# Where the gate's logits come from: turned heads and x1 in place of the turned x2, with gaps scaled by the root

## The chip, the cores and the metric

One Trainium2 chip, one of its cores. The core has five engines that run their own instruction streams: TensorE (PE in the profile, with its weight loads as PEld), VectorE (DVE), ScalarE (ACT), GpSimd (POOL) and SyncE (SP), which only issues DMAs here. The metric is the device time of one execution in microseconds; of several runs the median is taken.

## The reference, cut to what matters

A decoder layer on x of 8 batches x 256 rows x 128 features:

```python
x = layernorm(x + mixer(x))                    # state space mixer; its result is called x1
x = layernorm(x + cross_attention(x, ctx))     # 16 heads of 8 features, softmax over 256 rows; x2
#   cross_attention ends with: out @ Wo.T + bo
x = layernorm(x + ffn(x))
def ffn(inputs):
    gate_logits = inputs @ gate_kernel                         # 128 -> 8 experts
    weights, selected_experts = top_k(gate_logits, 2)
    weights = softmax(weights, axis=-1)                        # of two numbers: only their gap counts
    ...                                                        # sort the rows by expert
    intermediate = silu(h @ w0[e]) * (h @ w1[e])               # 128 -> 512
    layer_3 = intermediate @ wo[e]                             # 512 -> 128
    # out[row] = weights[0] * layer_3[first expert] + weights[1] * layer_3[second]
```

Layernorm has no weights of its own here: x2 = (r2 - mean) * root, r2 = x1 + heads @ Wo.T + bo, root = (variance + 1e-5)^-0.5.

## The kernel before, in words

**Stages.** A front stage normalizes, projects and makes keys and values. The middle is one program in steps, numbered from below zero to 80, written out by `middle_order` (L194 on): in each step the scores and exponentials of a pair of heads of one batch (64 such pair steps, 8 per batch, with the maxima 13 steps ahead of them), the weighing of values, and, at lags to the batch's last pair step, the work after attention (table `AFTER`, for the last two batches `SOONER`) and the mixer (`LAGS`, `TILE_LAGS`). The mixer of all batches runs early in the middle, that of batch b ending in the stage `query`, which makes the turned x1 into queries. Last comes the expert stage: 39 slot tiles of 128 rows, each gathered by an indirect DMA, multiplied with its expert's weights, and scattered.

**What sets the order.** Every engine walks the same list of steps and takes from it the stages that it has a part in, so an engine's queue holds its instructions in the list's order, whatever is ready. Waits are semaphores, written `q.wait_ge(s["name"], count)`: the engine stands until `name` was raised so often. `Bank` objects hold back TensorE until a bank of results in PSUM has been read. Nothing is scheduled at run time.

**The stages after attention, for a batch b of two tiles of 128 rows (before):**

- `evacuate` (VectorE copies weighed values to avT, L1107), `divide` in two halves (TensorE turns them back, L812; VectorE divides by the sums of the softmax, L1113, L1116, into o_sb).
- `turn_heads`: TensorE transposes o_sb (L820), ScalarE copies the result to oT (L1434).
- `out_project`: TensorE oT x Wo (L828); VectorE adds the residual x1 + bo that GpSimd made (cT, L1584), giving r2 (L1124), and takes its statistics (L1128, L1131); GpSimd makes the root from them (L1574, L1577), a multiply-add and a power.
- `x2_norm`: VectorE (r2 - mean) * root, two instructions (L1137). x2 lies in the buffer x_in.
- `split_x2`: TensorE transposes x2 (L836), ScalarE copies it to x2T, a half of cT (L1439); SyncE writes x2 to DRAM.
- `gate_top`: TensorE x2T x gate, 8 columns for each tile (L844); VectorE copies the logits (L1142), takes the two largest and their places (L1145, L1148), subtracts them (the gap, into row_src, L1151) and converts the places to float (topf, L1153).
- `choose`: one-hot rows of the chosen experts (L1158, L1162).
- `rank_chosen`: TensorE counts the rows ahead in each expert (L854 to L857), VectorE reads the counts and works out each row's place (L1168 to L1175).
- `place_chosen`: VectorE makes place_u, the address in a table (L1206); GpSimd writes row numbers and gaps to that table in DRAM by four indirect DMAs (L1595). For the last batch there is no time for that: `place_last` sets up selection matrices on VectorE (L1196 to L1198) and TensorE multiplies them (L867) in `slots_of_experts`, where the table is completed and the slots of the expert stage follow from it.

From step 38 on GpSimd and ScalarE also split the experts' weights, 24 pieces, one in a step (`split_weights`, ScalarE makes the head, GpSimd the rest in one instruction of 128x512, L1607); SyncE loads the weights into a ring of four buffers (`load_weights`), and a load waits in SyncE's queue behind what was written ahead of it.

Products on fp32 run in two passes, so an instruction in the listing stands twice in the trace.

## Time and profile before

| | us |
|---|---|
| three runs | 477.04, 477.2, 482.98 (median 477.2) |
| the profiled execution | 475.6 |
| its span, first to last instruction | 474.2 |
| busy: TensorE / its weight loads | 365.8 (77%) / 251.8 (53%) |
| busy: VectorE | 311.4 (66%) |
| busy: ScalarE / GpSimd | 232.9 (49%) / 241.4 (51%) |
| granted TensorE clock, mean | 0.753 |

No engine is busy all the time; the share by engine of the chain that ended last is PE 58%, DVE 25%, POOL 5%, and 12% others. The granted clock is 1.00 at 2.4 GHz and 0.50 at 1.2 GHz; values between are means over a stretch. Read the chain first for the lines that appear in it, then the timeline of the engine that is named, which gives for each instruction its start, its duration and in brackets the idle time before it with what ended that. A DMA's row on GpSimd is the time of its issue on that engine, not of the transfer.

### The profile page before, as it was taken

To read this page: it belongs to the slowest core of one execution; us is meant where nothing else is said; L and a number is where in the kernel's file an instruction comes from. 1 tells how busy PE (TensorE), PEld (TensorE's weight loads), DVE (VectorE), ACT (ScalarE), POOL (GpSimd) and SP (SyncE) were. 2 spreads that over 40 slices of the span, in tenths; PEclk is the share of its full clock that TensorE was granted. 3 is DMA by queue.
4 is the path that set the end of the run, shared out by engine and by line. 5 is a ranking of instruction groups with operands and counts; after the bars stand their busy time and mean duration, and the time that the engine had idled before them with its cause. 6 is when DMAs were issued, how large, how long until landed. Compare 5 with 4: busy or idle time off the path is not lost.

```text
span 474.2 us, 7878 instructions
## 1 busy us (share of the span) xinstructions
PE 365.8 (77%) x2489; PEld 251.8 (53%) x2489; DVE 311.4 (66%) x794; ACT 232.9 (49%) x455; POOL 241.4 (51%) x305
## 2 busy tenths in 40 slices
PE   2997788897887788879757695944699999999900
PEld 1665466564444354434323343434589999999800
DVE  3647344677679887898998737337266666666635
ACT  2775544232566645464637374400256656666504
POOL 3731676633335522523656657360747676764416
PEclk9999555555589978795867555556599999999955
DMA  8832315414504120415224232001101111111052
GB/s 283 310 120 69 107 30 166 145 61 109 146 27 144 56 83 26 112 53 176 62 67 126 67 105 68 13 14 44 50 30 52 46 51 46 51 46 35 29 188 88
DMA packets 40183, 41.47 MB, mean 87 GB/s; under 512 B 4912, under 2 KB 33904, under 8 KB 40144
## 3 DMA queue, kind: packets, MB, share of 16 engines
q1 hardware_dynamic: 35888, 34.13, 23.5%
q0 software_dynamic: 3392, 5.23, 4.2%
q10 hardware_dynamic: 864, 1.61, 0.9%
q8 instruction: 22, 0.36, 0.3%
q14 instruction: 17, 0.14, 0.1%
HBM read 26.98 MB, written 13.71 MB: 86 GB/s over the span
## 4 chain that ended last, share of the span: by engine, by line
PE 58%; DVE 25%; POOL 5%; issue 5%; DMA 3%; ACT 3%; SPq 0%; DVEq 0%; POOLq 0%; ACTq 0%
PE banks L897 12%; DVE nm L1091 7%; PE banks L801 6%; PE banks L921 5%; PE banks L753 4%; PE banks L701 4%; PE banks L909 4%; DVE topf L1153 4%; PE banks L721 3%; PE banks L624 2%; PE banks L922 2%; PE banks L812 2%; PE banks L844 2%; PE banks L744 2%; PE banks L736 1%
## 5 line engine op out<-in xcount | busy, mean ns | idle before, releaser
L1421 ACT ACTIVATE probs_all<-banks 128x1024 f32<-128x1024 f32 x64 | 65.5, 1023 | 64.9 <-PE banks L753 64.2
L1091 DVE TENSOR_REDUCE nm<-banks 128x4 f32<-128x1024 f32 x64 | 78.0, 1218 | 13.8 <-PE banks L744 13.0
L897 PE MATMUL banks<-w_split,scores_in 128*128 x234 | 65.7, 418 | 0.7 <-DVE scores_in L1264 0.7
L753 PE MATMUL banks<-scores_in 32*128 32x256 f32 x256 | 41.8, 411 | 18.3 <-DVE nm L1091 16.6
L1620 POOL DMA_INDIRECT y_dram<-avT,scatter_u x39 | 38.3, 983 | 33.1 <-DVE avT L1270 32.8
L801 PE MATMUL banks<-probs_all,vals 128*9 128x256 f32 x512 | 53.6, 501 | 2.0 <-DVE avT L1107 1.6
L1613 POOL DMA_INDIRECT scores_in<-x_dram,gather_i x39 | 37.8, 969 | 25.1 <-DVE scatter_u L1238 13.5
L897 PEld LDWEIGHTS banks<-w_split,scores_in 128*128 128x128 f32 x234 | 42.7, 196 | 8.2 <-issue 1.2
L1252 DVE TENSOR_TENSOR ctx_in<-ctx_in,banks 128x512 f32<-128x512 f32 x39 | 26.8, 688 | 30.7 <-ACT ctx_in L1466 30.7
L744 PE MATMUL banks<-scores_in 32*128 32x256 f32 x256 | 41.8, 412 | 5.0 <-DVE nm L1091 4.8
L753 PEld LDWEIGHTS banks<-scores_in 32*128 32x128 f32 x256 | 26.0, 245 | 36.5 <-DVE nm L1091 25.6
L1607 POOL TENSOR_TENSOR w_split<-ctx_in,w_split 128x512 fp32r<-128x512 f32 x24 | 30.2, 1269 | 28.2 <-ACT w_split L1450 28.1
L1466 ACT ACTIVATE ctx_in<-banks 128x512 f32<-128x512 f32 x39 | 23.4, 599 | 34.1 <-PE banks L897 34.1
L921 PE MATMUL banks<-w_split,scores_in 128*128 x156 | 38.4, 324 | 0.4 <-issue 0.4
L922 PE MATMUL banks<-w_split,scores_in 128*128 x156 | 34.7, 223 | 0.0
L1595 POOL DMA_INDIRECT table_dram<-row_src,place_u x28 | 27.7, 990 | 13.3 <-DVE place_u L1206 6.8
L1258 DVE TENSOR_TENSOR scores_in<-banks,scores_in 128x512 fp32r<-128x512 f32 x39 | 26.9, 691 | 9.1 <-ACT scores_in L1472 9.1
L744 PEld LDWEIGHTS banks<-scores_in 32*128 32x128 f32 x256 | 25.7, 245 | 10.0 <-DVE nm L1091 8.6
L921 PEld LDWEIGHTS banks<-w_split,scores_in 128*128 128x128 f32 x156 | 29.4, 188 | 2.5 <-issue 1.1
L922 PEld LDWEIGHTS banks<-w_split,scores_in 128*128 128x128 f32 x156 | 29.7, 191 | 1.4
L1554 POOL TENSOR_TENSOR y<-y,proj 128x256 f32<-128x256 f32 x16 | 14.4, 902 | 30.3 <-DVE y L1055 30.3
L701 PEld LDWEIGHTS banks<-xdt,ctx_in 128*128 128x128 f32 x128 | 23.9, 279 | 6.4 <-issue 3.6
(224 smaller groups left out, 791.6 us busy)
## 6 DMA issues: line engine op xcount, KB each, us to landing
scores_in<-k_dram SPq DMA_DIRECT2D x32, 128.0 KB, 2.8
scores_in<-q_dram SPq DMA_DIRECT2D x32, 128.0 KB, 3.1
ctx_in<-in_L_ffn_w SPq DMA_DIRECT2D x16, 256.0 KB, 2.7
cs_wide<-cs_dram SPq DMA_DIRECT2D x14, 256.0 KB, 3.8
k_dram<-split_qk SPq DMA_DIRECT2D x8, 256.0 KB, 2.5
q_dram<-split_qk SPq DMA_DIRECT2D x8, 256.0 KB, 2.2
ctx_in<-in_L_ffn_wo SPq DMA_DIRECT2D x8, 256.0 KB, 2.8
x_in<-in_x SPq DMA_DIRECT2D x4, 256.0 KB, 5.3
```

The lines of the kernel that those rows point to most:

```text
L701: m = TE.matmul(Y_SUMS[:, h * HP:(h + 1) * HP], decay[:, r, h, :], xdt[:, ring, h, :], start=True, stop=True)
L744: return TE.matmul(maxima_of(n)[:, i * BANK + k * S:i * BANK + (k + 1) * S], queries[rows_j, ring, r, k * P:(k + 1) * P], keys[rows_j, rin ...
L753: return TE.matmul(EXPS[:, i * BANK + k * S:i * BANK + (k + 1) * S], keys[rows_j, ring, r, k * P:(k + 1) * P], queries[rows_j, ring, r, :] ...
L801: m = TE.matmul(AV[32 * j:32 * j + HD + 1, r % 2 * S:(r % 2 + 1) * S], vals[:, TPS * b + k, GR * j + r, :], probs(2 * quad + j // 2)[:, j ...
L897: m = TE.matmul(bank(2 * slot + j), xT[:, i % XT, xh, :], all_weights[:, c + j * FF:][:, bass.ds(expert_at[i], FF)], start=n == 0, stop=n ...
L921: TE.matmul(yb[:, 0:2 * D], hsT[:, slot, 0, c * P:(c + 1) * P], w, start=c == 0, stop=False)
L922: m = TE.matmul(yb[:, 0:D], hsT[:, slot, 1, c * P:(c + 1) * P], all_weights[:, W_OUT + 2 * c * D:][:, bass.ds(expert_at[i], D)], start=Fal ...
L1091: V.tensor_reduce(most, maxima_of(n).rearrange("p (j k q) -> p j k q", j=2, k=TPS), AX_X, ALU.max, negate=True).then_inc(s["nmax"], 1)
L1421: C.activation(probs(n).rearrange("p j k q -> p (j k q)"), EXPS, ACT.Exp, scale=SCALE).then_inc(s["probs"], 1)
L1607: G.tensor_tensor(rest, raw, head.bitcast(F32), ALU.subtract).then_inc(s["w_lo"], 1)
L1613: G.indirect_dma_start(xg[:, i % XG, :], None, x2_dram[:, :], bass.IndirectOffsetOnAxis(ap=gather_i[:, i:i + 1].bitcast(U32), axis=0)).the ...
L1620: G.indirect_dma_start(y_dram[:, :], bass.IndirectOffsetOnAxis(ap=scatter_u[:, i:i + 1], axis=0), y_slot[:, i % Y_RING, :], None).then_inc ...
```

## The change

Since x2 is a normalization of r2 = x1 + heads Wo^T + bo, its product with the gate is root * (r2 x centred gate), with the gate's columns freed of their mean (the mean of r2 drops out). The changed kernel adds this up from two parts: x1 x centred gate + bo x centred gate, made in the mixer's `query`, and heads x (Wo^T x centred gate), made from the turned heads. The two largest are the same without the root, which is positive; the gap is multiplied by it.

- Two new stages in the early middle: `turn_gate` (step -26) transposes Wo and bo and makes the gate's column means; `gate_heads` (step -24) multiplies them with the centred gate into gate_o and gate_b.
- `query(b)` gets two products of 8 columns and an addition on VectorE into x1_gate.
- `gate_top` multiplies oT with gate_o and needs no x2; `split_x2` is gone from TensorE and ScalarE. SyncE's write of x2 goes to its stage `x2_norm`, one step earlier.
- New stage `gaps`: two scalings on VectorE after the root, in place of one subtraction in `gate_top`. The root's buffer is doubled, and GpSimd's root of batch b now waits for the gaps of batch b-1.
- Ranking and placing (with their four DMAs) go from lag 15 to 13, `gaps` with them; the lags of the last two batches are set anew, with logits, choice and output product in the step behind the turned heads.
- For the last batch the row numbers are selected first, then the slots counted, and the gaps are selected in `place_gaps` after x2.

```diff
 AFTER = (
-    (lambda b: (("rank_chosen", b), ("place_chosen", b)), 15),
+    (lambda b: (("rank_chosen", b), ("place_chosen", b)) + ((("gaps", b),) if b < B - 1 else ()), 13),
+    (lambda b: (("x2_norm", b),) + ((("gaps", b), ("place_gaps", b)) if b == B - 1 else ()), 7),
     (lambda b: (("gate_top", b), ("choose", b)), 9),
-    (whole("split_x2"), 8),
-    (whole("x2_norm"), 7),
...
-SOONER = (10, 9, 7, 6, 5, 4, 3, 2, 0)
+SOONER = (7, 7, 5, 5, 4, 3, 2, 0)
...
             def query(b):
                 mix_bank.wait()
                 q.wait_ge(s["x1T"], b + 1)
+                q.wait_ge(s["steps_v"], CENTRED)
+                for k in range(TPS):
+                    TE.matmul(MIX[:, k * NE:(k + 1) * NE], x1T[:, k * P:(k + 1) * P], gate_c[:, :], start=True, stop=True)
                 TE.matmul(MIX[:, S:2 * S], wq[:, :], x1T[:, :], start=True, stop=True).then_inc(s["q_mm"], 1)
-                mix_bank.freed_at(s["split_lo"], B + b + 1)
+                mix_bank.freed_at(s["x1_gate"], b + 1)
...
+            def gate_top(b):
+                freed(b).wait()
+                q.wait_ge(s["oT"], b + 1)
+                q.wait_ge(s["steps_v"], GATE_SET)
+                for k in range(TPS):
+                    m = TE.matmul(follow_up(b)[:, S + k * NE:S + (k + 1) * NE], oT[:, k * P:(k + 1) * P], gate_o[:, :], start=True, stop=True)
+                m.then_inc(s["gate_mm"], 1)
+                freed(b).freed_at(s["logit"], b + 1)
...
-            def split_x2(b):
-                q.wait_ge(s["x2"], TPS * b + 2)
-                freed(b).wait()
-                for k in range(TPS):
-                    m = TE.transpose(follow_up(b)[:, k * P:(k + 1) * P], x2[:, TPS * b + k, :], ident)
...
+                q.wait_ge(s["steps_v"], GATE_SET)
+                V.tensor_tensor(x1_gate[:, b], MIX[:, 0:TPS * NE].rearrange("p (k e) -> p k e", e=NE),
+                                gate_b[:, :].unsqueeze(1).to_broadcast([P, TPS, NE]), ALU.add).then_inc(s["x1_gate"], 1)
...
+            def gaps(b):
+                q.wait_ge(s["ln2"], b + 1)
+                q.wait_ge(s["consts_g"], ROWS_SET)
+                for k in range(TPS):
+                    V.tensor_scalar(row_src[:, b, :, k, 1], top[:, k, 1:2].to_broadcast([P, TOPK]), top[:, k, 0:1], rs2[:, b % 2, k:k + 1],
+                                    ALU.subtract, ALU.mult).then_inc(s["gap"], 1)
...
             def gate_top(b):
                 q.wait_ge(s["gate_mm"], b + 1)
-                V.tensor_copy(logit[:, :, :].rearrange("p t e -> p (t e)"), follow_up(b)[:, 0:TPS * NE]).then_inc(s["logit"], 1)
+                q.wait_ge(s["x1_gate"], b + 1)
+                V.tensor_tensor(logit[:, :, :], follow_up(b)[:, S:S + TPS * NE].rearrange("p (k e) -> p k e", e=NE), x1_gate[:, b],
+                                ALU.add).then_inc(s["logit"], 1)
...
                 q.wait_ge(s["x2"], TPS * b)
-                G.tensor_tensor(rs2[:, :], mv2[:, :, 1], minus_half[:, 0:TPS], ALU.pow).then_inc(s["ln2"], 1)
+                q.wait_ge(s["gap"], TPS * (b - 1))
+                G.tensor_tensor(rs2[:, b % 2, :], mv2[:, :, 1], minus_half[:, 0:TPS], ALU.pow).then_inc(s["ln2"], 1)
```

How instructions stand in the queues, at three places. GpSimd, the stretch in which the places of batch 2 are written and the root of batch 3 is made (mv and rs are the root, w_split the weights, table_dram the four DMAs, cT the residual of the next batch); before:

```order
L1607 TENSOR_TENSOR w_split<-ctx_in,w_split 128x512
L1574 TENSOR_SCALAR mv<-mv 128x2
L1577 TENSOR_TENSOR rs<-mv,minus_half 128x2
L1607 TENSOR_TENSOR w_split<-ctx_in,w_split 128x512
L1595 DMA table_dram<-row_src,place_u 16384x8 x4
L1607 TENSOR_TENSOR w_split<-ctx_in,w_split 128x4x128
L1584 TENSOR_TENSOR cT<-x,rest 128x256
L1607 TENSOR_TENSOR w_split<-ctx_in,w_split 128x512 x2
```

GpSimd, the same stretch of the changed kernel:

```order
L1642 DMA table_dram<-row_src,place_u 16384x8 x4
L1654 TENSOR_TENSOR w_split<-ctx_in,w_split 128x512
L1620 TENSOR_SCALAR mv<-mv 128x2
L1624 TENSOR_TENSOR rs<-mv,minus_half 128x2
L1654 TENSOR_TENSOR w_split<-ctx_in,w_split 128x512
L1654 TENSOR_TENSOR w_split<-ctx_in,w_split 128x4x128
L1631 TENSOR_TENSOR cT<-x,rest 128x256
L1654 TENSOR_TENSOR w_split<-ctx_in,w_split 128x512 x2
```

The four DMAs stood behind the root and one split; now they stand ahead of both.

VectorE, from the place numbers of batch 2 to the logits of batch 3 (nm are the maxima of scores, r_oT is r2, x_in is x2); before:

```order
L1206 SCALAR_TENSOR_TENSOR place_u<-topf,place 128x4
L1137 TENSOR_SCALAR x_in<-r_oT,mv,rs 128x128 x2
L1091 TENSOR_REDUCE nm<-banks 128x2x2
L1107 COPY avT<-banks 128x512
L1091 TENSOR_REDUCE nm<-banks 128x2x2
L1098 CAST nm_parts<-nm 128x8x4
L1100 TENSOR_TENSOR nm_parts<-nm,nm_parts 128x8x4
L1142 COPY logit<-banks 128x16
L1145 MAX top<-logit 128x8 x2
L1148 MAX_INDEX topi<-top,logit 128x8 x2
L1151 TENSOR_TENSOR row_src<-top 128x4
L1153 CAST topf<-topi 128x16
```

VectorE, the same place of the changed kernel:

```order
L1262 SCALAR_TENSOR_TENSOR place_u<-topf,place 128x4
L1180 TENSOR_SCALAR row_src<-top,rs 128x2 x2
L1127 TENSOR_REDUCE nm<-banks 128x2x2
L1160 TENSOR_TENSOR r_oT<-banks,cT 128x256
L1164 BN_STATS st<-r_oT 128x6 x2
L1167 BN_AGGR mv<-st 128x2 x2
L1127 TENSOR_REDUCE nm<-banks 128x2x2
L1173 TENSOR_SCALAR x_in<-r_oT,mv,rs 128x128 x2
L1127 TENSOR_REDUCE nm<-banks 128x2x2
L1143 COPY avT<-banks 128x512
L1127 TENSOR_REDUCE nm<-banks 128x2x2
L1134 CAST nm_parts<-nm 128x8x4
```

The place numbers stood directly ahead of x2 and behind its statistics; now the gaps, the residual with its statistics and two maxima stand between the place numbers and x2.

TensorE, from the last batch's turning back (first is the unit matrix, rest holds weights) to its ranking; before:

```order
L812 MATMUL banks<-first,avT 128x128 x8
L820 MATMUL banks<-first,o_sb 128x128 x2
L828 MATMUL banks<-rest,r_oT 128x128 x2
L836 MATMUL banks<-first,x_in 128x128 x2
L844 MATMUL banks<-rest,cT 128x8 x2
L855 MATMUL banks<-chosen,before_b 128x8
```

TensorE, the same place of the changed kernel:

```order
L824 MATMUL banks<-first,avT 128x128 x8
L832 MATMUL banks<-first,o_sb 128x128 x2
L856 MATMUL banks<-gate_o,r_oT 128x8 x2
L864 MATMUL banks<-rest,r_oT 128x128 x2
L875 MATMUL banks<-chosen,before_b 128x8
```

The product that makes the logits stood behind two transposes of x2; now it is the first that reads the turned heads (r_oT holds them too), ahead of the output product.

## Rows read from the trace of the kernel before

**Rows 1.** The page: the chain that ended last, by line, share of the span.

```profile
PE banks L897 12%; DVE nm L1091 7%; PE banks L801 6%; PE banks L921 5%; PE banks L753 4%; PE banks L701 4%; PE banks L909 4%; DVE topf L1153 4%; PE banks L721 3%; PE banks L624 2%; PE banks L922 2%; PE banks L812 2%; PE banks L844 2%; PE banks L744 2%; PE banks L736 1%
```

**Rows 2.** Timeline (start, duration in us; idle before, releaser), VectorE and GpSimd, 236 to 244.

```profile
236.60 1.29 POOL L1607 TENSOR_TENSOR w_split<-ctx_in,w_split 128x512 fp32r<-128x512 f32 x1
236.69 1.27 DVE L1151 TENSOR_TENSOR row_src<-top 128x4 f32<-128x4 f32 x1
237.82 0.74 POOL L1584 TENSOR_TENSOR cT<-x,rest 128x256 f32<-128x256 f32 x1
237.89 5.60 DVE L1153 CAST topf<-topi 128x16 f32<-128x16 uint32 x1
238.52 4.93 POOL L1607 TENSOR_TENSOR w_split<-ctx_in,w_split 128x512 fp32r<-128x512 f32 x4
```

**Rows 3.** Timeline of TensorE, transposes of x2 and turning back of heads.

```profile
232.04 0.44 PE L836 MATMUL banks<-first,x_in 128*128 128x128 f32 x2 [1.66 <-DVE x_in L1137]
...
245.67 1.12 PE L812 MATMUL banks<-first,avT 128*128 128x128 f32 x4 [5.46 <-DVE o_sb L1116]
...
295.66 1.12 PE L812 MATMUL banks<-first,avT 128*128 128x128 f32 x4 [4.75 <-DVE o_sb L1116]
```

**Rows 4.** Timeline of TensorE, the mixer at 60 to 73 and one gate product.

```profile
59.93 1.11 PE L711 MATMUL banks<-first,y 128*128 128x128 f32 x4 [2.19 <-POOL y L1554]
...
73.08 1.09 PE L711 MATMUL banks<-first,y 128*128 128x128 f32 x4 [1.18 <-DVE split_qk L1082]
...
234.75 1.02 PE L844 MATMUL banks<-rest,cT 128*128 128x8 f32 x4
```

**Rows 5.** Windows: us; busy PE, PEld, DVE, ACT, POOL; granted clock; DMA share; GB/s.

```profile
116.00:120.00 4.00, 4.00 (x16) 2.58 (x16) 1.60 (x2) 1.62 (x3) 0.00 (x0) 0.50 0.26 86
156.00:160.00 4.00, 2.36 (x36) 1.24 (x36) 3.36 (x5) 2.83 (x8) 1.79 (x3) 1.00 0.05 12
196.00:200.00 4.00, 4.00 (x30) 2.60 (x31) 3.58 (x16) 1.62 (x2) 2.66 (x4) 0.58 0.02 2
```

**Rows 6.** Timeline of VectorE and GpSimd, 227 to 236.

```profile
227.41 0.42 DVE L1124 TENSOR_TENSOR r_oT<-banks,cT 128x256 f32<-128x256 f32 x1
...
228.55 1.19 DVE L1091 TENSOR_REDUCE nm<-banks 128x4 f32<-128x1024 f32 x1
...
228.72 0.19 POOL L1574 TENSOR_SCALAR mv<-mv 128x2 f32<-128x2 f32 x1 [0.82 <-DVE mv L1131]
229.00 0.72 POOL L1577 TENSOR_TENSOR rs<-mv,minus_half 128x2 f32<-128x2 f32 x1
...
229.94 1.09 DVE L1172 TENSOR_TENSOR picked<-choice,rank 128x32 f32<-128x32 f32 x1
...
231.73 1.05 POOL L1595 DMA_INDIRECT table_dram<-row_src,place_u  x1 [0.76 <-DVE place_u L1206]
...
235.62 0.96 POOL L1595 DMA_INDIRECT table_dram<-row_src,place_u  x1 [0.30 <-issue]
```

**Rows 7.** Timeline of VectorE and GpSimd around 80.

```profile
80.14 0.61 POOL L1541 TENSOR_TENSOR xdt<-proj,dts 128x256 f32<-128x256 f32 x1
80.20 1.20 DVE L1076 TENSOR_SCALAR x<-r,mv,rs 128x128 f32<-128x128 f32 x2 [1.10 <-POOL rs L1570]
80.71 0.61 POOL L1543 TENSOR_TENSOR skip<-proj,rest 128x256 f32<-128x256 f32 x1
```

**Rows 8.** Timeline, all engines, the last batch after attention, 309 to 330.

```profile
309.52 1.95 PE L812 MATMUL banks<-first,avT 128*128 128x128 f32 x8
...
312.87 0.38 ACT L1434 ACTIVATE r_oT<-banks 128x256 f32<-128x256 f32 x1 [6.78 <-PE banks L820]
...
320.78 0.17 DVE L1142 COPY logit<-banks 128x16 f32<-128x16 f32 x1 [2.27 <-PE banks L844]
...
322.81 0.17 DVE L1168 TENSOR_TENSOR rank<-banks,count 128x16 f32<-128x16 f32 x1 [0.39 <-PE banks L857]
...
329.34 0.60 DVE L1228 TENSOR_TENSOR x<-probs_all,banks 128x256 f32<-128x256 f32 x1
```

More of the change, by code:

```diff
@@ L402, in build @@
         yT = w_in[:, 0:TPS * 2 * P].rearrange("p (k c l) -> p k c l", k=TPS, c=2)
-        x2T = cT[:, 1, :]
+        woT, boT = (cT[:, 1, i * P:(i + 1) * P] for i in range(2))
         x2 = x_in
@@ L865, in slots_of_experts @@
                     q.wait_ge(s["steps_v"], LAST_ROWS + i)
-                    for c, row in enumerate((at_row, gap_row)):
-                        m = TE.matmul(bank(c)[:, 0:P], at_tile[:, i, :], row[:, i, :], start=i == 0, stop=i == TOPK * TPS - 1)
-                m.then_inc(s["steps_pe"], 1)
+                    TE.matmul(bank(0)[:, 0:P], at_tile[:, i, :], at_row[:, i, :], start=i == 0, stop=i == TOPK * TPS - 1)
                 q.wait_ge(s["steps_v"], USED)
                 TE.matmul(bank(5)[:, 0:1], before_b[:, :], used_b[:, :], start=True, stop=True).then_inc(s["steps_pe"], 1)
+                for i in range(TOPK * TPS):
+                    q.wait_ge(s["steps_v"], LAST_GAPS + i)
+                    m = TE.matmul(bank(1)[:, 0:P], at_tile[:, i, :], gap_row[:, i, :], start=i == 0, stop=i == TOPK * TPS - 1)
+                m.then_inc(s["steps_pe"], 1)
                 q.wait_ge(s["steps_v"], TABLE_SET)
@@ L1196, in place_last, with place_gaps @@
                     own.step(V.tensor_scalar(at_tile[:, i, :], column, numbers[:, i:i + 1], None, ALU.is_equal))
-                    own.step(V.tensor_scalar(at_row[:, i, :], column, at[:, i:i + 1], row_src[:, b, k, tile, 0:1], ALU.is_equal, ALU.mult))
+                    V.tensor_scalar(at_row[:, i, :], column, at[:, i:i + 1], row_src[:, b, k, tile, 0:1],
+                                    ALU.is_equal, ALU.mult).then_inc(s["steps_v"], 1)
+                q.wait_ge(s["counted"], B)
+                own.step(V.tensor_tensor(of_row[:, :], count[:, :], of_expert, ALU.mult))
+                own.settle()
+                own.step(V.tensor_reduce(rows_of[:, :], of_row[:, :], AX_X, ALU.add))
+                own.settle()
+                for u in (used, used_b):
+                    V.tensor_tensor(u[:, :], rows_of[:, :], limit, ALU.is_gt).then_inc(s["steps_v"], 1)
+            def place_gaps(b):
+                at = place_at[:, 1]
+                q.wait_ge(s["gap"], TPS * B)
+                for i in range(TOPK * TPS):
+                    k, tile = divmod(i, TPS)
                     V.tensor_scalar(gap_row[:, i, :], column, at[:, i:i + 1], row_src[:, b, k, tile, 1:2],
@@ L1211, in slots_of_experts @@
             def slots_of_experts():
-                q.wait_ge(s["counted"], B)
-                own.step(V.tensor_tensor(of_row[:, :], count[:, :], of_expert, ALU.mult))
-                own.settle()
-                own.step(V.tensor_reduce(rows_of[:, :], of_row[:, :], AX_X, ALU.add))
-                own.settle()
-                for u in (used, used_b):
-                    V.tensor_tensor(u[:, :], rows_of[:, :], limit, ALU.is_gt).then_inc(s["steps_v"], 1)
                 q.wait_ge(s["steps_pe"], USED_MM)
```

80 lines of the change are left out of this document (49 added, 31 removed).

## The prediction, made before the changed kernel was run

> **What bounds the kernel now.** I read the page first, then the chain of waits, then the timelines of the engines around the places that the change touches. In the chain the reader is to see one line that does not belong there: a conversion of 16 numbers per row, the line named topf, holds 4% of the span [rows 1]. The timeline shows why [rows 2]: VectorE starts it at 237.89 us and ends it 5.60 us later, at the moment when GpSimd has finished a stretch of one addition and four weight splits without a gap (238.52 + 4.93 = 243.45). The small subtraction ahead of it waits 1.27 us in the same way. TensorE pays: its next transposes start after 5.46 us of idleness there, and after 4.75 us at the last of three such places, batches 3, 4 and 5 [rows 3]. GpSimd has that stretch of work because four indirect DMAs (from 231.73 to 235.62 + 0.96, so 4.85 us) held its queue up [rows 6]. Two more stretches matter. From 60 to 128 us TensorE runs at 1.2 GHz and the chain lies on it [rows 4, 5]. And after attention the last batch goes through one serial chain to the expert stage [rows 8].
>
> **The change, part by part.**
>
> *Query step of the mixer.* Each of the eight batches gets two more products of 8 columns. The nearest row is the old gate product of the same shape: 1.02 us from first to last at 1.2 GHz, about 0.95 where it follows other work [rows 4]. Batches 0 to 3 lie where the clock is 0.50 [rows 5], and there L736 is on the path: L711 waits until VectorE has emptied the bank (1.18 us at 73.08) [rows 4]. So 4 x 0.95 = 3.8 us, and 0.2 for each of those four for the new addition that empties the bank later: 0.8. Batches 4 to 7 lie where the clock is 1.00 and VectorE is busy 3.36 of 4 us [rows 5]; the products hide behind its maxima, the addition does not: 4 x 0.2 = 0.8. The turned weights (two transposes, then a product, then two products of 8 columns) cost 2.2 us of TensorE once by the same row; the first part falls into the 2.19 us that TensorE waits before 59.93 [rows 4], the second does not: 0.9. Sum **+6.3**, between 2.5 (two of the four hidden behind maxima) and 8.
>
> *GpSimd's queue.* Ranking, and with it the four DMAs of batch b-1, moves two steps ahead: it now stands in front of the root of batch b instead of behind it. VectorE's normalization of x2 needs this root. From the place numbers on, GpSimd needs 0.3 to start, 4.85 for the DMAs, 1.27 for one weight split and 1.0 for the root (its two instructions, 228.72 to 229.72 before): 7.4 us [rows 2, 6]. VectorE has in the meantime two maxima (1.2 each) and the residual with its statistics (227.41 to 228.55, 1.14): 3.5 us. So VectorE stands **4 us** in front of x2 for batches 3, 4 and 5. Behind it in its queue are the next maxima, which release TensorE's scores, and the evacuation, which releases the weighing; TensorE can run on for about two steps.
>
> When the root is out, GpSimd goes straight on with splits, and x2 is two operations of the kind that GpSimd keeps out. How long? Rows from earlier show this kind of operation against two GpSimd instructions in a row [rows 7]: two of them started at 80.20, and both were done at 81.40, 0.08 after the second GpSimd instruction, so the first went through between the two. By this, x2 waits for two splits, 2.5 us less its own 0.3: 2.2. By the conversion of [rows 2] it waits for the whole stretch, 5.5. I take 2.2, because the operation is the same.
>
> In return the conversion finds a queue that has been worked off: the stretch after the root is root, split, split, addition, split, and the next weights are asked for by SyncE only behind the wait for x2, which now stands one step earlier in its queue; their 2.7 us of landing leave GpSimd idle when the conversion comes. Removed: 5.4 + 1.1, and 0.9 that the product in the ranking lost to a split [rows 2, 6]. Added: 4.1 + 2.2 and 0.1. So **-1.1** for each of batches 3 and 4. For batch 5 there are no maxima left, TensorE sets the pace, and it no longer stops at the transposes of x2, for which it waited 1.66 us at 232.04 [rows 3]: -1.8. Batches 1 and 2 have the same order without the split: at most 2.8 each, less what the mixer gives VectorE to do; I take +1.3 for the two. Sum **-2.7**.
>
> The Trainium skill, page "SBUF — State Buffer", section "SBUF: two separate sides", says that of a VectorE operation of this kind and a GpSimd operation, whichever starts first holds the shared ports for its whole instruction and the other is blocked. By that sentence the conversion would have been free at the end of the addition, 238.56; the trace has 243.49, so its rule is borne out by [rows 7] and not by [rows 2].
>
> *Work that hides.* The two transposes of x2 and ScalarE's copy go; their 1.1 us per batch lay beside VectorE's work, except as counted above. The wait for VectorE's count between ranking and turned heads, now in one step, costs TensorE at most 1 us per batch, which it would spend waiting for maxima. Two scaled gaps in place of one subtraction: 0.2 us per batch, in the 4 us above. If the cover of maxima were gone, these would cost some 3 us.
>
> *The end.* The last gate product now needs only the turned heads. Before, 7.53 us passed from their copy (313.25) to the logits (320.78) [rows 8]; now 1.1: the product's 1.02 [rows 4] and a start. Heads come 0.6 later: the evacuation of batch 7 stands behind the gaps and x2 of batch 6, whose root stands behind the DMAs of batch 5; I put ranking 5 at 301 (an estimate: its new step is the last one with weighing ahead of it), its places 1.0 later, the DMAs' end 0.3 + 4.85 after that, at 307.2, the root's at 308.2; gaps, x2 and the copy take it to 310.1, where before the turning began at 309.52 [rows 8]. Between choice and ranking (2.03 us before, 320.78 to 322.81) the residual's 1.14 now stands in VectorE's queue, and partly covers TensorE's turn: +0.8. What follows to the table's sum at 329.34 keeps its 6.5 us: fewer selections ahead of the slots, but x2, gaps and gap rows between. The DMAs of batch 6 end at about 314 and the table is back in time; x2 reaches DRAM some 2 us before the first gather. Sum -7.53 + 1.1 + 0.6 + 0.8 = **-5.0**, between -2 and -7.
>
> **The sum.** +6.3 - 2.7 - 5.0 = -1.4. The profiled execution took 475.6 us (span 474.2, 1.4 around it), so 474.2; the median of the runs is 1.6 higher, 477.2, so **475.8**.
>
> **The rivals.**
>
> *x2 waits for the whole stretch of splits* (the other side). For: the three conversions, and it is the same GpSimd work. Against: [rows 7]. It costs 3.3 more at each of three batches, some of it given back because SyncE's loads come later: +8.5, so 484. It decides from the first split after the root on.
>
> *The conversion still meets a full queue.* The root's wait is added, but GpSimd has not worked off its splits when the choice of batch 3 comes; then nothing is removed. For: in eight steps GpSimd has 8 splits, 4 DMAs, an addition and a root, 17 us, in a stretch of about 25. Against: the loads behind x2. Three times 5.5 comes back: 492.
>
> *The products in the mixer are hidden anyway.* For: TensorE also waits for maxima from 92 us on. Against: the chain there names TensorE. 3.8 less: 472.
>
> *The clock stays up.* Where TensorE waited for x2, the granted clock fell afterwards; in 196 to 200 us it was 0.58 with TensorE busy all 4 us, while VectorE had 0.4 us free [rows 5]. With no wait of TensorE on x2 it could stay at 2.4 GHz, worth at most what VectorE leaves free, some 1.4 us in each of four stretches: 470. Against: VectorE still stands in front of x2, and TensorE behind it.
>
> **How the numbers follow.** Forecast 0.43 (its own range 472 to 480); whole stretch 0.20; full queue 0.12; hidden products 0.13; clock 0.12. Two per cent, about what a measurement of this kernel can tell from no change, is 9.5 us: below 467.7 lie the clock case together with hidden products and the end at its better bound, 0.14; above 486.7 the full queue and the whole stretch with the mixer at its upper bound, 0.18; within, 0.68. The range 467 to 488 leaves out the full queue and the fast corner.
>
> **What would show it.** In the changed profile: idle time of VectorE before x2 of about 4 us for batches 3 to 5, ended by GpSimd's root; x2 operations of 1.2 us each (5 if the stretch counts); the conversion under 1.5 us; TensorE's first score some 3 us later than before; the last logits about 1.1 us after the turned heads, and the first gather 5 us nearer to the end of attention. The prediction is wrong if the conversion keeps its 5.6 us, if VectorE finds the root ready, or if the mixer does not grow.

## The result, and the profile after

| | before | changed |
|---|---|---|
| median of ten executions each, us | 478.18 (475.31 to 482.98) | 483.37 (481.29 to 490.57) |
| profiled execution / its span, us | 475.6 / 474.2 | 483.15 / 481.8 |
| busy PE / DVE / ACT / POOL, us | 365.8 / 311.4 / 232.9 / 241.4 | 370.5 / 299.4 / 230.1 / 241.3 |
| granted TensorE clock, mean | 0.753 | 0.755 |

The ratio is 1.0111, interval 1.0061 to 1.0161: slower by some 5 us, where the prediction said 475.8, a little faster than before. (Executions of one kernel spread by over 1.5% with the mean granted clock, the kernel before in one series from 475.06 at 0.748 to 483.0 at 0.728, and ratios are formed without the disturbed ones, so a ratio and a quotient of medians can differ.)

Where the 7.6 us between the two profiled spans arise is read from marks that both traces have: the 1st, 14th, 38th and 62nd exponential of the scores on ScalarE, the last turning back of heads, the first gather. Timelines of the kernel before, then of the changed one, ScalarE and GpSimd:

```profile
120.83 1.02 ACT L1421 ACTIVATE probs_all<-banks 128x1024 f32<-128x1024 f32 x1 [2.13 <-PE banks L753]
...
154.98 1.02 ACT L1421 ACTIVATE probs_all<-banks 128x1024 f32<-128x1024 f32 x1 [1.25 <-PE banks L753]
...
222.79 1.02 ACT L1421 ACTIVATE probs_all<-banks 128x1024 f32<-128x1024 f32 x1 [1.72 <-PE banks L753]
...
297.55 1.02 ACT L1421 ACTIVATE probs_all<-banks 128x1024 f32<-128x1024 f32 x1 [5.21 <-PE banks L753]
...
331.36 1.05 POOL L1613 DMA_INDIRECT scores_in<-x_dram,gather_i  x1 [13.49 <-DVE scatter_u L1238]
```

```profile
125.62 1.02 ACT L1471 ACTIVATE probs_all<-banks 128x1024 f32<-128x1024 f32 x1 [2.13 <-PE banks L765]
...
162.28 1.02 ACT L1471 ACTIVATE probs_all<-banks 128x1024 f32<-128x1024 f32 x1 [1.25 <-PE banks L765]
...
233.72 1.02 ACT L1471 ACTIVATE probs_all<-banks 128x1024 f32<-128x1024 f32 x1 [0.71 <-PE banks L765]
...
307.09 1.02 ACT L1471 ACTIVATE probs_all<-banks 128x1024 f32<-128x1024 f32 x1 [1.20 <-PE banks L765]
...
338.54 1.05 POOL L1660 DMA_INDIRECT scores_in<-x_dram,gather_i  x1 [9.64 <-DVE scatter_u L1287]
```

With the turning back of the last heads (309.52 in [rows 8], 320.23 below) the differences of these marks, each less the one ahead of it, give a ledger against the prediction's own terms:

| stretch | predicted, us | measured, us |
|---|---|---|
| start to 14th exponential (queries of batches 0 to 4) | +5.7 (6.3 less 3 x 0.2) | +7.3 |
| to the 38th (batches 0 to 2 behind attention) | +1.9 (1.3 and 3 x 0.2) | +3.6 |
| to the 62nd (batches 3 to 5) | -4.0 | -1.4 |
| to the last turning back of heads | +0.6 | +1.2 |
| to the first gather | -5.6 | -3.5 |
| to the end | 0 | +0.4 |
| sum | -1.4 | +7.6 |

Every stretch came out later than forecast. The rows compare one trace with one trace, and the first row is in part the clock and not the mixer (see the order alone, below).

**Batch 3, answering to [rows 2, 3, 6].** VectorE, GpSimd and TensorE of the changed kernel:

```profile
238.64 1.05 POOL L1642 DMA_INDIRECT table_dram<-row_src,place_u  x1 [14.31 <-DVE row_src L1180]
...
242.53 0.96 POOL L1642 DMA_INDIRECT table_dram<-row_src,place_u  x1 [0.30 <-issue]
243.51 1.28 POOL L1654 TENSOR_TENSOR w_split<-ctx_in,w_split 128x512 fp32r<-128x512 f32 x1
...
245.15 0.72 POOL L1624 TENSOR_TENSOR rs<-mv,minus_half 128x2 f32<-128x2 f32 x1
245.86 2.47 POOL L1654 TENSOR_TENSOR w_split<-ctx_in,w_split 128x512 fp32r<-128x512 f32 x2
```

```profile
239.13 0.42 DVE L1160 TENSOR_TENSOR r_oT<-banks,cT 128x256 f32<-128x256 f32 x1
...
245.90 2.51 DVE L1173 TENSOR_SCALAR x_in<-r_oT,mv,rs 128x128 f32<-128x128 f32 x2 [4.43 <-POOL rs L1624]
...
253.13 0.59 DVE L1195 CAST topf<-topi 128x16 f32<-128x16 uint32 x1
```

```profile
226.46 1.04 PE L813 MATMUL banks<-probs_all,vals 128*9 128x256 f32 x8 [3.33 <-DVE avT L1143]
...
250.20 1.04 PE L813 MATMUL banks<-probs_all,vals 128*9 128x256 f32 x8 [6.80 <-DVE avT L1143]
```

The residual is done at 239.55, but the root stands behind four DMAs and a split: VectorE waits 4.43 us (4.67 and 4.16 for batches 4 and 5). The two instructions of x2 then take 2.51 us, each as long as one split. The conversion of 5.60 us in [rows 2] is down to 0.59. But TensorE's stall is not gone: it has moved from the turning back (5.46 us) to the weighing (6.80 us), which waits for the evacuation behind x2. In the chain that ended last (the page, by line), the conversion's 4% have made way for 4% of GpSimd's DMAs:

```profile
PE banks L919 12%; DVE nm L1127 6%; PE banks L943 5%; PE banks L813 5%; POOL table_dram L1642 4%; PE banks L765 4%; PE banks L710 4%; PE banks L931 4%; PE banks L633 3%; PE banks L824 3%; PE banks L730 2%; PE banks L944 2%; DVE x_in L1173 2%; PE banks L756 2%; PE banks L720 2%
```

**The mixer, answering to [rows 4].** TensorE of the changed kernel, the mixer's transposes (L720) and the new products (L747):

```profile
60.80 1.12 PE L720 MATMUL banks<-first,y 128*128 128x128 f32 x4 [1.34 <-POOL y L1600]
...
71.92 1.02 PE L747 MATMUL banks<-gate_c,x1T 128*128 128x8 f32 x4 [0.47 <-ACT x1T L1452]
...
75.24 1.08 PE L720 MATMUL banks<-first,y 128*128 128x128 f32 x4 [1.26 <-DVE x_gate L1107]
...
144.22 1.02 PE L747 MATMUL banks<-gate_c,x1T 128*128 128x8 f32 x4
```

From one L720 to the next it takes 14.44 us; before 13.15 (59.93 to 73.08). Part of that is the second piece of the turned weights; the next two batches were 0.93 longer each. The product at 144.22 ran at half clock, in microseconds in which the kernel before had the full one. Windows of the changed kernel, and one of the kernel before (columns as in [rows 5]):

```profile
138.00:142.00 4.00, 3.43 (x36) 1.12 (x36) 4.00 (x5) 3.07 (x6) 3.25 (x5) 0.76 0.08 14
142.00:146.00 4.00, 3.56 (x23) 1.99 (x22) 1.69 (x2) 1.41 (x2) 0.00 (x0) 0.50 0.27 66
```

```profile
142.00:146.00 4.00, 2.75 (x37) 1.21 (x36) 3.61 (x6) 2.32 (x4) 2.25 (x3) 1.00 0.59 183
```

**The end, answering to [rows 8].** All engines and SyncE's queue, changed kernel:

```profile
320.23 1.97 PE L824 MATMUL banks<-first,avT 128*128 128x128 f32 x8 [2.91 <-DVE avT L1143]
...
323.59 0.38 ACT L1485 ACTIVATE r_oT<-banks 128x256 f32<-128x256 f32 x1 [8.57 <-PE banks L832]
...
325.09 0.17 DVE L1186 TENSOR_TENSOR logit<-banks,x_gate 128x16 f32<-128x16 f32 x1 [2.28 <-PE banks L856]
...
327.74 0.14 DVE L1210 TENSOR_TENSOR rank<-banks,count 128x16 f32<-128x16 f32 x1
...
336.27 0.61 DVE L1277 TENSOR_TENSOR x<-probs_all,banks 128x256 f32<-128x256 f32 x1 [2.27 <-DMA probs_all<-table_dram]
```

```profile
319.60 12.81 SPq L565 DMA_DIRECT2D x_dram<-x_in  x2
332.52 0.36 SPq L591 DMA_DIRECT2D probs_all<-table_dram  x1
```

Copy to logits: 323.97 to 325.09, 1.1 us as forecast. Logits to ranking: 2.65 (forecast 2.03 + 0.8). Ranking to the table's sum: 8.53, forecast 6.5. The sum waits 2.27 us for the table: SyncE issues the table's read at 332.52, behind the last write of x2, which is now made after the choice.

### The profile page after: what moved, and what is told of

It reads as the page before. It is cut to its first block, busy times and chain, and to the rows that moved or that the text cites. A ratio compares the mean times of both kernels' runs of the same rounds, so it can differ in the third digit from the quotient of the medians.

```text
span 481.8 us, 7932 instructions
## 1 busy us (share of the span) xinstructions
PE 370.5 (77%) x2513; PEld 258.4 (54%) x2513; DVE 299.4 (62%) x814; ACT 230.1 (48%) x447; POOL 241.3 (50%) x305
## 4 chain that ended last, share of the span: by engine, by line
PE 59%; DVE 17%; POOL 10%; issue 8%; DMA 3%; ACT 2%; SPq 0%; DVEq 0%; POOLq 0%; ACTq 0%
PE banks L919 12%; DVE nm L1127 6%; PE banks L943 5%; PE banks L813 5%; POOL table_dram L1642 4%; PE banks L765 4%; PE banks L710 4%; PE banks L931 4%; PE banks L633 3%; PE banks L824 3%; PE banks L730 2%; PE banks L944 2%; DVE x_in L1173 2%; PE banks L756 2%; PE banks L720 2%
## 5 line engine op out<-in xcount | busy, mean ns | idle before, releaser
L813 PE MATMUL banks<-probs_all,vals 128*9 128x256 f32 x512 | 52.5, 491 | 22.2 <-DVE avT L1143 21.4
L765 PE MATMUL banks<-scores_in 32*128 32x256 f32 x256 | 40.5, 400 | 21.2 <-DVE nm L1127 16.6
L765 PEld LDWEIGHTS banks<-scores_in 32*128 32x128 f32 x256 | 25.1, 237 | 43.6 <-DVE nm L1127 26.4
L1660 POOL DMA_INDIRECT scores_in<-x_dram,gather_i x39 | 37.8, 969 | 21.2 <-issue 11.6
L756 PE MATMUL banks<-scores_in 32*128 32x256 f32 x256 | 40.5, 401 | 4.5 <-DVE nm L1127 4.5
L756 PEld LDWEIGHTS banks<-scores_in 32*128 32x128 f32 x256 | 24.8, 237 | 9.4 <-DVE nm L1127 8.1
L710 PEld LDWEIGHTS banks<-xdt,ctx_in 128*128 128x128 f32 x128 | 24.9, 289 | 6.8 <-issue 3.9
```

The costliest lines, as they stand in the source:

```text
L710: m = TE.matmul(Y_SUMS[:, h * HP:(h + 1) * HP], decay[:, r, h, :], xdt[:, ring, h, :], start=True, stop=True)
L756: return TE.matmul(maxima_of(n)[:, i * BANK + k * S:i * BANK + (k + 1) * S], queries[rows_j, ring, r, k * P:(k + 1) * P], keys[rows_j, rin ...
L765: return TE.matmul(EXPS[:, i * BANK + k * S:i * BANK + (k + 1) * S], keys[rows_j, ring, r, k * P:(k + 1) * P], queries[rows_j, ring, r, :] ...
L813: m = TE.matmul(AV[32 * j:32 * j + HD + 1, r % 2 * S:(r % 2 + 1) * S], vals[:, TPS * b + k, GR * j + r, :], probs(2 * quad + j // 2)[:, j ...
L1660: G.indirect_dma_start(xg[:, i % XG, :], None, x2_dram[:, :], bass.IndirectOffsetOnAxis(ap=gather_i[:, i:i + 1].bitcast(U32), axis=0)).the ...
```

## The experiments

Times are medians; "late" and "early" are the lags 15 and 13 of ranking and places. Ratios are to the kernel before, run on the same chip. The runs come from several series, in which the kernel before had medians from 475.7 to 478.2 us, so across series the ratios compare and the medians do not.

**The mixer's products.** Left out (the logits then lack the part of x1 and rows go to other experts, so only the time is read):

```diff
             def query(b):
-                for k in range(TPS):
-                    TE.matmul(MIX[:, k * NE:(k + 1) * NE], x1T[:, k * P:(k + 1) * P], gate_c[:, :], start=True, stop=True)
```

> The changed kernel with the two 8-column products of x1 left out of the query step (the addition on VectorE stays and reads what the bank holds, so the logits lack the part of x1 and rows go to other experts). Theory A: these products lie on TensorE's path and move the whole middle: about 1 us in each of batches 0 to 3, and the 2.5 us more by which batch 4's mixer was late because TensorE's granted clock fell to 0.50 there; the median falls by 4 to 6.5 us, from 483.4 to 477 to 479.5, and the first exponential starts near 121.8 instead of 125.6. Rival B: the shift up to the first exponential comes from the turned weights and the clock, and the products lie in waits: less than 1.5 us is gained, 482 to 483.

479.94 us, ratio 1.0058 (1.0033 to 1.0083): 3.4 us less than the changed kernel by medians, 2.5 by ratios. ScalarE:

```profile
122.47 1.02 ACT L1469 ACTIVATE probs_all<-banks 128x1024 f32<-128x1024 f32 x1 [2.13 <-PE banks L763]
```

The first exponential started 3.15 us earlier, 0.8 for each of four batches. That is next to Theory A, just short of its range: the products are on the path. To see what they cost without the clock's part, count from a mark ahead of the first new instruction, TensorE's transposes of cs in the mixer: they start at 46.89 before, 47.75 in the changed kernel and 48.00 here. From there to the first exponential it takes 73.94, 77.87 and 74.47 us. So the mixer of batches 0 to 3 and the turned weights cost 3.9 us, 3.4 of them the products. The step of clock is another thing: between the 8th and 9th exponential this trace too lost 2.6 us against the kernel before, with no product there.

**Where the order costs.** Ranking, places and gaps of batches 0 to 4 late:

```diff
 def after_attention(n):
...
-            if n == PAIRS_B * (b + 1) + 1 + (sooner if b >= B - len(BANKS_END) else lag):
+            if lag == 13 and b < 5:
+                lag_b = 15
+            else:
+                lag_b = lag
+            if n == PAIRS_B * (b + 1) + 1 + (sooner if b >= B - len(BANKS_END) else lag_b):
```

> The changed kernel with ranking, places and gaps of batches 0 to 4 two steps later, where they stood before, so that GpSimd makes the root of batches 1 to 5 ahead of the four DMAs again. The waits of VectorE ahead of x2 (0.5, 2.2, 4.4, 4.7, 4.2 us) go, the conversion's 5.6 us come back. Theory A (the two stalls are worth about the same, and TensorE at half clock sets the pace of batches 4 and 5 either way): 482 to 484, within 1 us of the changed kernel. Rival B (the prediction's exchange: the new order saves 1.1 us in each batch): 485.5. Rival C (the new order is what cost batches 1 to 5 their shortfall of some 5 us): 478 to 479.

478.58 us, ratio 1.0034 (1.0003 to 1.0064): Rival C, and against my theory. x2 finds the root ready (x2 itself takes 0.60 us in batches 1 to 5), and the stall is back, but not everywhere. VectorE of this kernel, batches 3 and 5, then GpSimd at batch 5:

```profile
245.10 1.79 DVE L1199 CAST topf<-topi 128x16 f32<-128x16 uint32 x1
246.93 5.49 DVE L1204 TENSOR_TENSOR choice<-rest,topf 128x16 f32<-128x16 f32 x1
...
293.01 0.59 DVE L1177 TENSOR_SCALAR x_in<-r_oT,mv,rs 128x128 f32<-128x128 f32 x2
...
297.18 0.24 DVE L1199 CAST topf<-topi 128x16 f32<-128x16 uint32 x1
297.45 0.26 DVE L1204 TENSOR_TENSOR choice<-rest,topf 128x16 f32<-128x16 f32 x2
```

```profile
297.75 0.96 POOL L1646 DMA_INDIRECT table_dram<-row_src,place_u  x1 [0.30 <-issue]
298.73 1.28 POOL L1658 TENSOR_TENSOR w_split<-ctx_in,w_split 128x512 fp32r<-128x512 f32 x1
```

In batch 3 (and 4) the choice stands 5.49 us, as the conversion did before. In batch 5 it is done at 297.71, a microsecond before the splits begin: TensorE no longer waits for x2 to be transposed, and the subtraction ahead of the conversion is gone, so the logits come while GpSimd still issues DMAs (2.4 us behind the start of the first of the four, where it was 3.7 before). The other half of the change had removed that stall already.

To part the DMAs from the ranking, only GpSimd's DMAs of batches 0 to 4 went late, as a stage of their own:

```diff
 AFTER = (
+    (lambda b: (("place_dmas", b),), 14),
...
+            if lag == 14:
+                lag_b = 15 if b < 5 else 13
...
-                          mix_residual=mix_residual, evacuate=evacuate, out_project=out_project, place_chosen=place_chosen,
+                          mix_residual=mix_residual, evacuate=evacuate, out_project=out_project, place_dmas=place_chosen,
```

> The changed kernel where for batches 0 to 4 only GpSimd's four DMAs stand two steps later, behind the root of the next batch; VectorE and TensorE rank as early as in the changed kernel. It parts the two things that the earlier run with all of ranking put later (478.58 against 483.37) had moved together. Theory A: the DMAs ahead of the root in GpSimd's queue are what costs: x2 finds its root ready (no wait over 0.5 us), and the time is that of the earlier run, 478 to 479.5. Rival B: it is the ranking itself, ahead of the turned heads on TensorE and VectorE, that holds both up: 482 to 484 as in the changed kernel, although the waits ahead of x2 are gone.

479.56 us (473.03 to 484.09), ratio 0.9945 (0.9889 to 1.0001). Both are below the changed kernel, and the ratio is even below the all-late kernel's: it is the DMAs ahead of the root that cost, not the early ranking. That is Theory A by its cause. How much was not settled: the executions spread by 2.3%, with five of ten above 481 us, and x2 still waited 1.12 us for the root in batch 5.

Then early for some batches only; the edit is the first of the two with `b < 5 and b not in (0, 1)`, `(2, 3)` or `(4,)`:

> The changed kernel with ranking, places and gaps early (13) for batches 0 and 1 alone, at their old place (15) for 2, 3 and 4; all five late gave 478.58, all five early 483.37. So the roots of batches 1 and 2 stand behind the four DMAs. Theory A: VectorE, which sets the pace there (busy 37 of 44 us), stands 0.5 and 2.2 us ahead of x2 and TensorE 3.3 us after the second; the stretch from exponential 21 to 37 is 3 to 4 us longer: 482. Rival B, the prediction's price for these two batches (1.3 in all): 480. Rival C: nothing here, all of the loss is in the later batches: 478.6.

> The same with batches 2 and 3 early: the roots of batches 3 and 4 stand behind the DMAs, the others ahead. Theory A: this is where the prediction's exchange holds, a wait of 4.5 us and 1.9 us of x2 for a stall of 5.5 us and more on the choice: 1 us gained for each, 476.6, with the stretch from exponential 37 to 53 near the length before instead of 1.5 to 2 us above it. Rival B: no gain, 478.6, since TensorE at 1.2 GHz sets the pace in batch 4. Rival C: it costs as much as in the others: 480.5.

> The same with batch 4 alone early: the root of batch 5 stands behind the DMAs. Theory A: with the late order batch 5's choice ends ahead of the weight splits, so there is no stall left that the early order could save; it adds the wait of 4.2 us and 1.9 us of x2, of which TensorE feels 3.4: 482, with exponential 53 to 61 some 3.4 us longer than with the late order. Rival B, the prediction's price for batch 5 (1.8 us gained): 476.8.

| early for batches | roots behind DMAs | us | ratio (interval) |
|---|---|---|---|
| none of 0 to 4 | none of 1 to 5 | 478.58 | 1.0034 (1.0003 to 1.0064) |
| 0, 1 | 1, 2 | 482.59 | 1.0102 (1.0042 to 1.0161) |
| 2, 3 | 3, 4 | 474.33 | 0.9965 (0.9929 to 1.0001) |
| 4 | 5 | 483.10 | 1.0160 (1.0108 to 1.0213) |
| all (the changed kernel) | 1 to 5 | 483.37 | 1.0111 (1.0061 to 1.0161) |

Theory A held in all three, with a larger gain for batches 2 and 3 than expected (3.3 us by ratios, where 2 were). By ratios (times 478) early ranking costs 3.3 us for roots 1 and 2, gains 3.3 for roots 3 and 4, and costs 6.0 for root 5. These three add up to +6.0, but all early against all late is only +3.7, and the interval of the second row overlaps that of the first, so the single prices need the traces beside them. Against the trace of the all-late kernel, roots 1 and 2 cost 3.3 us from the 14th to the 38th exponential, and roots 3 and 4 gain 4.0 from the 38th to the 62nd. For root 5 the programs differ only behind the 54th exponential; here it and the 62nd, all late first, then batch 4 early:

```profile
282.29 1.02 ACT L1475 ACTIVATE probs_all<-banks 128x1024 f32<-128x1024 f32 x1 [4.99 <-PE banks L769]
...
303.26 1.01 ACT L1475 ACTIVATE probs_all<-banks 128x1024 f32<-128x1024 f32 x1
```

```profile
283.29 1.02 ACT L1472 ACTIVATE probs_all<-banks 128x1024 f32<-128x1024 f32 x1 [5.03 <-PE banks L766]
...
307.60 1.02 ACT L1472 ACTIVATE probs_all<-banks 128x1024 f32<-128x1024 f32 x1 [1.20 <-PE banks L766]
```

Root 5 costs 3.3 us there, and 3.7 up to the turning back of the last heads. The rest of the 6.0 does not come from this root as far as the trace shows: it was 3.2 us late at the 22nd exponential already, where the two programs are still the same. The three prices from the traces add up to +3.0. What VectorE pays for root 5 stands in one row, a wait of 4.08 us and 2.51 for x2 where the all-late kernel has no wait and 0.59, with nothing bought for it:

```profile
296.19 2.51 DVE L1174 TENSOR_SCALAR x_in<-r_oT,mv,rs 128x128 f32<-128x128 f32 x2 [4.08 <-POOL rs L1625]
...
302.28 0.17 DVE L1196 CAST topf<-topi 128x16 f32<-128x16 uint32 x1
```

**The order alone, in the kernel before:**

```diff
-    (lambda b: (("rank_chosen", b), ("place_chosen", b)), 15),
+    (lambda b: (("rank_chosen", b), ("place_chosen", b)), 13),
```

> The kernel before with one number changed: ranking and places two steps earlier (13 for 15) for batches 0 to 5, nothing else of the change. Theory A: the same exchange as in the changed kernel: VectorE stands some 4.5 us ahead of x2 for batches 3 to 5 until GpSimd's root, the conversion needs under 1 us, and the sum is nearly zero: 477 to 479.5 against 478.2. Rival B: here x2 is also what TensorE's transposes and the logits wait for, so the late x2 costs more than in the changed kernel: 481 to 484. Rival C: the prediction's own price, 1.1 us a batch gained: 474.5 to 476.

483.94 us, ratio 1.0149 (1.0075 to 1.0223), from four executions between 481.27 and 486.24: Rival B by the time. VectorE, then TensorE:

```profile
241.00 2.53 DVE L1137 TENSOR_SCALAR x_in<-r_oT,mv,rs 128x128 f32<-128x128 f32 x2 [3.56 <-POOL rs L1577]
...
248.31 0.17 DVE L1153 CAST topf<-topi 128x16 f32<-128x16 uint32 x1
```

```profile
243.58 0.69 PE L836 MATMUL banks<-first,x_in 128*128 128x128 f32 x2 [5.38 <-DVE x_in L1137]
```

The same exchange, and TensorE's transposes wait 5.38 us. But its place isn't Rival B's: in the trace batches 3 to 5 gained 3.2 us (38th to 62nd exponential), batches 1 and 2 lost 2.7 (22nd to 38th), and 3.5 were lost from the 62nd to the first gather. This trace also settles the step of clock: up to its 22nd step the program is that of before, and yet it lost 2.6 us between the 8th and 9th exponential, as the changed kernel lost 3.5, while the all-late kernel lost 0.4. Its granted clock was 0.50 from 142 to 146 us, where the kernel before had 1.00. At the 14th exponential it stood 4.15 us behind the kernel before. Of the fourteen traces of this case eight lost 2.2 to 3.5 us at this place, some with the mixer's products and some without, and the others 0.4 at most: it comes without the change too.

**The end.** The last write of x2 behind the table's read:

```diff
             def x2_norm(b, last=False):
+                if b == B - 1 and not last:
+                    return
...
             SY.dma_start(table_rows, table_dram.rearrange("(r c) w -> r (c w)", c=P)).then_inc(a["table_in"], 16)
+            x2_norm(B - 1, True)
```

> The changed kernel with the last batch's write of x2 put behind the table's read in SyncE's queue. Theory A: the table's read, issued at 332.5 behind a write that waits for x2 at 332.1, made the table's sum 2.0 us late (336.27, idle 2.27 us until the table's DMA); now it is read when the last four DMAs have landed, and the sum follows on the slot count as before: 2.0 us less, 481.4. Rival B: the DMAs of batch 6, issued until 324.7, land so late that the read can't start before about 330: 0.5 us less or nothing. Rival C: the gathers then wait for the write of x2, which now starts later: no gain.

486.62 us, ratio 1.0214 (1.0144 to 1.0284), from four executions that spread from 482.04 to 489.79: no theory's time. Its trace shows the edit at work. SyncE, then VectorE:

```profile
326.88 0.33 SPq L593 DMA_DIRECT2D probs_all<-table_dram  x1
```

```profile
336.06 0.61 DVE L1280 TENSOR_TENSOR x<-probs_all,banks 128x256 f32<-128x256 f32 x1 [0.99 <-PE banks L894]
```

From logits (326.14) to the sum it takes 9.9 us, 1.3 less than in the changed kernel, and the sum now waits for TensorE. So it was run again in the steadier all-late kernel:

> Ranking, places and gaps of batches 0 to 4 at their old place (478.58) together with the table's read ahead of the last write of x2. In the trace of the second edit alone the table's sum no longer waited for the read (336.06 with batch 7's logits at 326.14: 9.9 us, 11.2 in the changed kernel). Theory A: 1.2 us less, 477.3, as the trace of that edit shows; its median of 486.6 came from few runs at a low clock. Rival B: the edit itself costs, through a write of x2 that the first gathers then wait for: 479 to 481.

478.14 us, ratio 1.0027 (0.9987 to 1.0067), against 478.58: as far as can be told, no loss, and a gain of 1 us isn't resolved.

**The products behind the query product,** in a bank of their own, on top of that:

```diff
+                TE.matmul(MIX[:, S:2 * S], wq[:, :], x1T[:, :], start=True, stop=True).then_inc(s["q_mm"], 1)
+                mix_bank.freed_at(s["split_lo"], B + b + 1)
+                misc.wait()
                 for k in range(TPS):
-                    TE.matmul(MIX[:, k * NE:(k + 1) * NE], x1T[:, k * P:(k + 1) * P], gate_c[:, :], start=True, stop=True)
-                TE.matmul(MIX[:, S:2 * S], wq[:, :], x1T[:, :], start=True, stop=True).then_inc(s["q_mm"], 1)
-                mix_bank.freed_at(s["x1_gate"], b + 1)
+                    m = TE.matmul(MISC[:, k * NE:(k + 1) * NE], x1T[:, k * P:(k + 1) * P], gate_c[:, :], start=True, stop=True)
+                m.then_inc(s["x1g_mm"], 1)
+                misc.freed_at(s["x1_gate"], b + 1)
...
```

> The same, and in the query step the products of x1 with the gate come behind the query product and go to another bank, so that ScalarE and VectorE can split the queries while TensorE makes them. Without these products altogether 3.4 us were gained (479.94 against 483.37). Theory A: 1 us in each of the batches 0 to 3 lies ahead of the query product in a chain that ends with the bank being freed; moved behind it about half lies in waits that TensorE has anyway (1.3, 0.5 and 0.5 us ahead of the next transposes): 1.5 to 2 us less than the kernel without this edit, about 475.5. Rival B: TensorE has no idle time to give in the mixer, so the order inside the step changes nothing: 477.

475.93 us, ratio 0.9971 (0.9930 to 1.0012), 2.2 less: Theory A. TensorE's transposes:

```profile
61.14 1.12 PE L727 MATMUL banks<-first,y 128*128 128x128 f32 x4 [1.34 <-POOL y L1611]
...
74.64 1.09 PE L727 MATMUL banks<-first,y 128*128 128x128 f32 x4 [0.52 <-DVE split_qk L1114]
...
87.58 1.11 PE L727 MATMUL banks<-first,y 128*128 128x128 f32 x4
```

The second pair is 12.94 us apart, 12.81 before: the products cost TensorE 0.13 us there once they lie in a wait.

**The change for the last batch alone,** in the kernel before (batch 7 has the products, the logits from its heads, scaled gaps, and the table's read ahead of the write; batches 0 to 6 are as before):

```diff
             def query(b):
...
+                if b == B - 1:
+                    for k in range(TPS):
+                        TE.matmul(MIX[:, k * NE:(k + 1) * NE], x1T[:, k * P:(k + 1) * P], gate_c[:, :], start=True, stop=True)
...
             def gate_top(b):
                 freed(b).wait()
+                if b < B - 1:
+                    q.wait_ge(s["x2T"], b + 1)
...
+                    return
                 q.wait_ge(s["oT"], b + 1)
...
```

> The kernel before, with the change applied to the last batch alone: the products of x1 and the logits from the turned heads for batch 7, its gaps scaled, the table's read ahead of the last write of x2; batches 0 to 6 as before. Theory A: the chain behind attention gets the 3.5 us shorter that the changed kernel has shown there, and 1.2 more for the table; the mixer pays for the turned weights and one batch, 1 us: 477.4 - 3.7 = 473.7. Rival B: the shorter end was in part a late start (batch 7's heads stand behind batch 6's DMAs and root in either kernel), so only 1 to 2 us come: 476.

473.98 us, ratio 0.9946 (0.9914 to 0.9978): Theory A. From heads to the first gather it takes 17.12 us in its trace (310.90 to 328.02), 21.84 before. With ranking early for batches 2 to 4 on top:

> The kernel before with the change for the last batch alone (473.98), and ranking two steps earlier for batches 2, 3 and 4, where the old kernel has its three conversions of 5.6 us. Theory A: the exchange gains about what the kernel before with all ranks early showed from exponential 37 to 61, 3.2 us in three batches: 471 to 472. Rival B: in the kernel before the late x2 also holds up TensorE's transposes and with them the logits, so nothing is left: 474 to 475.

471.85 us, ratio 0.9900 (0.9849 to 0.9951): Theory A again, and faster than both kernels. The intervals of this run and the one ahead of it overlap, so how much of the 2.2 us between them the ranking gave is not resolved. Its row for batch 3 shows what is exchanged; in this kernel, with late ranking, the conversion does stall in batches 3, 4 and 5 (5.6 us each):

```profile
238.06 2.51 DVE L1200 TENSOR_SCALAR x_in<-r_oT,mv,rs 128x128 f32<-128x128 f32 x2 [3.48 <-POOL rs L1661]
...
245.36 0.17 DVE L1229 CAST topf<-topi 128x16 f32<-128x16 uint32 x1
```

## Why the prediction was wrong, point by point

*Mixer, +6.3.* The mechanism was right (on the path, about 0.9 us in each batch at 1.2 GHz), the size too large. For batches 0 to 3 and the turned weights 5.5 us were forecast and 3.9 measured: the products 3.4 (forecast 3.8), the additions and the turned weights 0.5 (forecast 1.7). The 0.8 for batches 4 to 7 was not measured apart. That the ledger nevertheless shows +7.3 up to the 14th exponential is in the main the clock's: 0.86 us of it stood there at 47.75, ahead of the first new instruction, and 3.5 came at the 9th exponential.

*GpSimd's queue, -2.7.* This is the step that failed. Its single rows came as forecast: a wait of 4.4 us ahead of x2 (forecast 4), x2 held up by two splits and not by the stretch (2.51 us), the conversion free. Its sum had two errors. "For batch 5 ... -1.8": the stall that was to be saved there was no longer there to save. I compared the new order with the trace of before; it had to be compared with the new program in the old order, where the choice ends before the splits start. The new order cost 3.7 us at this root by the traces, 6.0 by ratios. "Batches 1 and 2 ... I take +1.3": measured 3.3. VectorE, busy 37.8 of 43.9 us there in the all-late kernel, has little to give; a wait of 2.16 us ahead of x2 became one of 3.33 us on TensorE. Only "-1.1 for each of batches 3 and 4" held in direction, with 1.7 each by ratios and 2.0 by the traces (its own terms, 7.4 less 6.4, give 1.0). Together the order costs 0.8% (3.7 us; 1.0111 against 1.0034) instead of gaining 0.6%, and that turns the sign: it is 6.4 us of a total that was missed by 6.7. In the old order the kernel stood at +1.6 us, near the +1.3 of the two other terms together. That nearness is luck: the mixer cost less than forecast, and the end gained less.

*The end, -5.0.* The ledger has -2.3 (+1.2 and -3.5). The logits came 6.4 us sooner, as forecast, and the heads 1.2 later instead of 0.6. "The table is back in time" failed: I followed the four DMAs, and not the read that stands behind the write of x2 in SyncE's queue. From ranking to the table's sum it took 2.0 us more than forecast; with the read ahead of the write 1.3 came back in the trace, which the time could not resolve.

*The rivals.* The whole stretch (x2 of 5 us), the full queue (conversion of 5.6) and the hidden products did not come: rows and runs above. The clock did not stay up: its mean was 0.753 before and 0.755 after.

The Trainium skill, page "SBUF — State Buffer", section "SBUF: two separate sides", lets the one that starts first, of a GpSimd operation and a VectorE operation that uses the shared ports, keep them for its whole instruction. x2 agrees: two instructions, two splits, 2.51 us. The choice does not: it waited 5.49 us across an addition and four splits in a row.

## What to carry to other kernels

When a change removes work and also reorders a queue, price the new order against the new program in the old order: the removed work may already have dissolved the stall that the reordering is to save. A reordering that moves slow issues (here 4.85 us of indirect DMAs) ahead of a small result that another engine waits for is worth deciding batch by batch; the same two steps gained ahead of two roots and lost over the other three. And for each step that moves later, read who stands behind it in the DMA queue.

## What the runs showed of the hardware that was not expected

Against the same back-to-back splits of GpSimd, two kinds of VectorE instruction fared differently: the normalization (tensor with scalars) got in between two splits every time (2.51 us for two), the choice of the all-late kernel and the conversion of [rows 2] (two tensors, a type conversion) only when the whole run was over (5.49 and 5.60 us). It does not go by the kind of instruction alone: the conversion of the all-late kernel got in between a split and the addition (1.79 us), and so did the first choice instruction in batch 3 of the kernel with the products behind the query product (2.01 us), while the second then waited 5.59 us. Why was not tried. And the granted clock of the same instructions differed between executions: between the 8th and 9th exponential, programs that are alike up to there lost 0 or 2.6 us.
